# Where two engines load the expert number of a tile, in the expert stage of a two-layer kernel

## The chip, the core and the metric

The kernel runs on one core of one Trainium2 chip. The metric is the device time of one execution in microseconds (us). The kernel before takes 2217.26 us, the median of three runs (2217.25, 2217.26 and 2218.76 us). A core has five engines that work side by side: TensorE (PE, matrix products), VectorE (DVE), ScalarE (ACT), GpSimd (POOL) and SyncE (SP). Each has its own list of instructions and a sequencer that reads them in order. They wait for each other by semaphores. Data moves between HBM and SBUF by 16 DMA engines.

## The reference, cut to what matters

Two layers, each an attention and a feed-forward part with modulated layer norms around them, on x of 2048 tokens by 512 channels. The change lies in the feed-forward part of the first layer, a mixture of 64 experts. Each token goes to its 8 best experts, some of them rerouted by a similarity table. A routed pair (token, expert) is multiplied by that expert's two weight matrices:

```
x = hidden_states.reshape(-1, h)                  # 2048 x 512
top_val, top_idx = lax.top_k(probs, TOP_K)        # 8 of 64 experts a token
...
xs = x[tok]                                       # 16384 rows, sorted by expert
gu = lax.ragged_dot(xs, jnp.swapaxes(gate_up_proj, 1, 2), group_sizes)
gate, up = jnp.split(gu, 2, axis=-1)
hact = jax.nn.silu(gate) * up                     # 192 columns
y = lax.ragged_dot(hact, jnp.swapaxes(down_proj, 1, 2), group_sizes)
out = jnp.zeros_like(x).at[tok].add(y * w[:, None])
```

Everything is computed in 32-bit floats on TensorE in this stage.

## The kernel before, in words

The program is a row of stages with a barrier between them: modulation, attention of layer 0, routing, experts, attention of layer 1, feed-forward of layer 1. The expert stage (lines 1081 to 1350) is the one that changes.

The routed pairs are laid out in tiles of 128 rows, all rows of one tile belonging to one expert. The number of tiles depends on the data, so the stage is a loop that runs over two tiles at a time and ends by a test of a register. The table `tile_expert` in SBUF, on one partition, holds the expert number of each tile.

Every engine runs the same schedule of turns. In `turn(before, g, after)` three tiles are in flight: the tile `g` in the middle, the one before it and the one after it.

- POOL fetches the 128 token rows of a tile from `h_moe` in HBM by an indirect DMA (line 1175, the gather), about two turns before PE transposes them, and adds the 128 result rows of a finished tile to `x_sum` in HBM by another (line 1164, the scatter).
- PE does, in this order in a turn: two transposes of the hidden rows of the tile before (line 1202, after a wait for `hidden_done`), the gate and up product of tile g (line 1211, four products of 384 columns against the expert's weights), four transposes of the token rows of the tile after (line 1220), and the down product of the tile before (line 1228).
- ACT copies hidden transposes (line 1242), computes silu of the gate half (line 1247) and copies the transposed token rows (line 1252).
- DVE multiplies silu, the routing weight and the up half into `hidden` (line 1315, which raises `hidden_done`), then copies two small columns for the tile after (lines 1321 and 1322: the slot numbers for a later gather, and the routing weight, which is read from the row at column C plus the expert number; it raises `w_read`), then scales the finished rows (lines 1327 and 1328, which raises `y_out`). In the first 30 turns of the loop it also does a slice of other work behind every second turn.
- SP keeps a ring of four experts' weights filled.

PE needs the expert number of tile g to address the weights of the gate and up product, and that of the tile before for the down product. DVE needs that of the tile after for line 1322. In the kernel before, PE does this for tile g as the first thing of its turn (line 1196) and for the tile before right ahead of line 1228 (line 1224); DVE does it as the first thing of its turn (line 1309).

Of the kernel before, what the change touches and what calls it, by code (L numbers as in the profile page):

```python
# [29 lines left out]
E = 64  # L30
# [57 lines left out]
def wait_tile(eng, sem, per, tile, k=None):  # L88

    if isinstance(tile, int) and tile < 0:  # L90
        return
    eng.wait_ge(sem, tile * per + (per if k is None else k))

def shift(tile, by):

    return tile + by
# [11 lines left out]
def adaln_two_layers(nc, a, out):  # L109
    ctx = ExitStack()  # L110
    with ctx:
        def sb(name, shape, dt=F32):
            return ctx.enter_context(nc.sbuf_tensor(name, shape, dt))
# [39 lines left out]
        tile_expert = sb("tile_expert", [1, SLOTS + 2], I32)  # L153
# [69 lines left out]
        with ExitStack() as ph, nc.Block() as block:  # L223
# [16 lines left out]
            @block.sync  # L240
            def _(sp):
                sp.dma_start(cols, a["c_cols"][:, 0]).then_inc(c_in, 16)
                w = a["L0_wmod"].rearrange("(k p) (j n) -> j p k n", p=P, j=6)
                for j in range(6):
                    sp.dma_start(wm[:, j], w[j]).then_inc(wm_in[j], 16)
# [55 lines left out]
        with ExitStack() as ph, nc.Block() as block:  # L301
# [74 lines left out]
            def schedule(turn):  # L376

                tile = lambda t: t if 0 <= t < NT else None
                block = lambda b: b if 0 <= b < NB else None
                for m in range(-3, NT + 3):  # L380
                    turn(g=block((m + 3) // 2) if m % 2 else None, f=None if m % 2 else block(m // 2 + 1),
                         s=tile(m), p=tile(m - 1), w=tile(m - 2), z=tile(m - 3))
# [698 lines left out]
        with ExitStack() as ph, nc.Block() as block:  # L1081
# [110 lines left out]
            @block.tensor  # L1192
            def _(pe):
                def turn(before, g, after):
                    if g is not None:
                        e_g = pe.value_load(tile_expert[0:1, bass.ds(g[0], 1)], min_val=0, max_val=E - 1)
                    if before is not None:
                        t, b, _ = before
                        wait_tile(pe, hidden_done, 1, t)
                        wait_tile(pe, hT_out, 1, shift(t, -2))  # L1200
                        for n in range(2):
                            mm = nc.tensor.transpose(psum[4 + b][0:FH, n * P:(n + 1) * P], hidden[:, b, n * FH:(n + 1) * FH], ident[:])  # L1202
                        mm.then_inc(hT_mm, 1)
                    if g is not None:
                        t, b, _ = g
                        e = e_g
                        wait_tile(pe, xT_out, 1, t)
                        wait_tile(pe, hidden_done, 1, shift(t, -2))
                        pe.wait_ge(experts_ready, e + 1)
                        for k in range(KC):  # L1210
                            mm = nc.tensor.matmul(psum[2 + b][:, 0:2 * FI], xgT[:, b, k],  # L1211
                                                  up_ring[:, bass.ds((e % RING) * UPW + k * 2 * FI, 2 * FI)],
                                                  start=(k == 0), stop=(k == KC - 1))
                        mm.then_inc(gu_mm, 1)
                    if after is not None:
                        t, b, half = after
                        wait_tile(pe, x_in[b], 16, half)
                        wait_tile(pe, xT_out, 1, shift(t, -2))
                        for k in range(KC):
                            mm = nc.tensor.transpose(psum[b][:, k * P:(k + 1) * P], xg[:, b, k * P:(k + 1) * P], ident[:])  # L1220
                        mm.then_inc(xT_mm, 1)
                    if before is not None:
                        t, b, _ = before
                        e = pe.value_load(tile_expert[0:1, bass.ds(t, 1)], min_val=0, max_val=E - 1)
                        wait_tile(pe, hT_out, 1, t)
                        wait_tile(pe, y_out, 1, shift(t, -2))
                        for n in range(2):
                            mm = nc.tensor.matmul(psum[6 + b][:], hiddenT[:, b, n],  # L1228
                                                  down_ring[:, bass.ds((e % RING) * DOWNW + n * C, C)],
                                                  start=(n == 0), stop=(n == 1))  # L1230
                        mm.then_inc(y_mm, 1)
                pe.sem_inc(y_mm, 1)
                schedule(pe, turn)

            @block.scalar
# [20 lines left out]
            def _(dve):  # L1256
# [48 lines left out]
                    st.did(tt(x, x, cols(down_scale[:], n).unsqueeze(1).to_broadcast([P, FT, COLS]), ALU.mult))  # L1305

                def turn(before, g, after):
                    if after is not None:
                        e = dve.value_load(tile_expert[0:1, bass.ds(after[0], 1)], min_val=0, max_val=E - 1)
                    if g is not None:  # L1310
                        t, b, _ = g
                        wait_tile(dve, gate_done, 1, t)
                        wait_tile(dve, hT_mm, 1, shift(t, -2))
                        wait_tile(dve, w_read, 1, t)
                        nc.vector.scalar_tensor_tensor(hidden[:, b], gate_act[:, b], row_w[:, b:b + 1], psum[2 + b][:, FI:2 * FI],  # L1315
                                                       ALU.mult, ALU.mult).then_inc(hidden_done, 1)
                    if after is not None:
                        t, b, half = after
                        wait_tile(dve, x_in[b], 16, half)
                        wait_tile(dve, hidden_done, 1, shift(t, -2))  # L1320
                        nc.vector.tensor_copy(st_tok[:, b], column(shift(t, 2)))
                        nc.vector.tensor_copy(row_w[:, b:b + 1], xg[:, b, bass.ds(e + C, 1)]).then_inc(w_read, 1)  # L1322
                    if before is not None:
                        t, b, half = before
                        wait_tile(dve, y_mm, 1, t, 2)
                        wait_tile(dve, y_added[b], 16, shift(half, -1))
                        nc.vector.tensor_copy(st_dst[:, b], column(t))  # L1327
                        nc.vector.tensor_tensor(y[:, b], psum[6 + b][:], mod[:, 0, 5], ALU.mult).then_inc(y_out, 1)  # L1328
                def sure(turn):
                    with dve.Fori(1, NT) as i:  # L1330
                        st.loop(i - 1, DVE_M)
                        even(turn, i)
                        odd(turn, i)
                        finish_mod(i - 1)
                    st.end(NT - 1)
                    with dve.Fori(NT, SURE) as i:
                        n = i - NT
                        st.loop(n, DVE_W)
                        even(turn, i)
                        transform_low(n)  # L1340
                        odd(turn, i)
                        transform_high(n)
                    st.end(NT - 1)
# [884 lines left out]
```

## Time and profile before

| | |
|---|---|
| median of three runs | 2217.26 us |
| the profiled execution, its own time | 2218.76 us |
| its span, first to last instruction | 2216.9 us |
| PE busy | 2003.4 us, 90% of the span |
| DVE, ACT, POOL busy | 1003.7, 742.1, 734.7 us |
| expert stage | from about 398 to 1206 us of the span |
| granted TensorE clock, mean of the span | 0.953 |

The profile is one execution of the program. Its page gives busy times of engines over the span, the same in 40 slices, the DMA queues, the chain of work that ended last, and the costliest groups of instructions. Starts in the timeline are in microseconds from the first instruction. PE is the stream of matrix products and PEld the stream of weight loads that goes with it; a 32-bit product shows as two records. The names "PEldq" and "DVEq" mark steps of an engine's sequencer, such as register loads: these are not counted as busy, and their starts are shown to a tenth of a microsecond only. The idle time of an engine that another work hides costs nothing.

### The profile page before, as it was taken

Reading aid. Unit: us, or ns where it says so; the run is one execution under the profiler, and the core shown is the slowest. Engines: PE = TensorE matmul, PEld = TensorE weight load, DVE = VectorE, ACT = ScalarE, POOL = GpSimd, SP = SyncE. Lnnn points to the kernel's source line nnn. Section 1 sums busy time; section 2 is a strip of 40 time slices with the busy share of each in tenths; the row PEclk is TensorE's granted clock in tenths of the full one; section 3 lists DMA queues with packets and bytes.
Section 4 is the critical chain, followed back from the end, with each engine's and each line's share of the span. In section 5 each row is a group of like instructions: output and inputs, shape, how many; then the busy total and the mean of one; then the engine's idle time right before and its main releaser. Section 6 shows DMA issues by size and latency. Waiting matters only on the chain. (4 is left out here: it accounts for less than half of the span.)

```text
span 2216.9 us, 38693 instructions
## 1 busy us (share of the span) xinstructions
PE 2003.4 (90%) x11188; PEld 1317.8 (59%) x11189; DVE 1003.7 (45%) x3238; ACT 742.1 (33%) x1747; POOL 734.7 (33%) x668
## 2 busy tenths in 40 slices
PE   4799869899999999999997389999949999999998
PEld 1666644455555555555554156666527878788787
DVE  2467658343555322222222366766524453443432
ACT  0233227222222222222222067777713332323221
POOL 1144320354555455545554354544121101011000
PEclk8799979999999999999999689999969999999999
DMA  6222522688878788888885311000012121121210
GB/s 234 100 79 82 177 93 77 151 220 207 198 181 202 186 181 219 217 214 195 212 218 97 110 33 33 29 27 4 1 48 67 58 86 58 58 85 58 84 67 20
DMA packets 107128, 258.55 MB, mean 117 GB/s; under 512 B 25488, under 2 KB 29200, under 8 KB 106896
## 3 DMA queue, kind: packets, MB, share of 16 engines
q1 hardware_dynamic: 68240, 163.61, 23.1%
q0 software_dynamic: 35552, 88.63, 20.0%
q10 hardware_dynamic: 3232, 4.95, 0.6%
q8 instruction: 63, 1.03, 0.2%
q14 instruction: 41, 0.34, 0.1%
HBM read 196.55 MB, written 59.54 MB: 116 GB/s over the span
## 5 line engine op out<-in xcount | busy, mean ns | idle before, releaser
L1211 PE MATMUL bank<-arena 128*128 x1272 | 440.0, 489 | 1.6 <-ACT arena L1252 0.9
L1164 POOL DMA_INDIRECT x_sum<-arena x158 | 254.4, 1610 | 185.3 <-DVE arena L1328 162.2
L1211 PEld LDWEIGHTS bank<-arena 128*128 128x128 f32 x1272 | 229.8, 191 | 132.9 <-issue 7.1
L1228 PE MATMUL bank<-arena 96*128 x632 | 299.0, 595 | 3.3 <-issue 3.2
L1175 POOL DMA_INDIRECT arena<-h_moe,arena x158 | 155.7, 986 | 223.6 <-DVE arena L1322 215.1
L1924 PE MATMUL bank<-x_hi,w_hi 128*128 128x512 f32 x512 | 200.9, 392 | 6.0 <-DVE x_lo L2057 6.0
L1315 DVE SCALAR_TENSOR_TENSOR arena<-arena,bank 128x192 f32<-128x192 f32 x159 | 66.0, 415 | 309.9 <-ACT arena L1247 309.9
L1924 PE MATMUL bank<-x_hi,w_lo 128*128 128x512 f32 x512 | 199.4, 389 | 0.0
L1924 PE MATMUL bank<-x_lo,w_hi 128*128 128x512 f32 x512 | 199.2, 389 | 0.0
L1247 ACT ACTIVATE arena<-bank 128x192 f32<-128x192 f32 x159 | 52.7, 331 | 359.4 <-PE bank L1211 359.4
L1228 PEld LDWEIGHTS bank<-arena 96*128 96x128 f32 x632 | 107.2, 190 | 82.6 <-issue 82.5
L2137 DVE SCALAR_TENSOR_TENSOR ffn_arena<-bank,ffn_arena,mod 128x512 f32<-128x512 f32 x64 | 48.1, 751 | 221.2 <-PE bank L1924 174.3
L1242 ACT COPY arena<-bank 96x256 f32<-96x256 f32 x158 | 58.2, 368 | 224.5 <-PE bank L1202 224.5
L1524 ACT ACTIVATE arena<-arena 128x256 f32<-128x256 f32 x256 | 127.2, 504 | 11.0 <-DVE arena L1731 10.7
L1905 POOL TENSOR_TENSOR ffn_arena<-ffn_arena,neg_half 128x1 f32<-128x1 f32 x16 | 8.8, 548 | 360.1 <-DVE ffn_arena L2071 360.1
L1327 DVE COPY arena<-slot_rows 128x1 int32 (+1 forms) x158 | 24.3, 154 | 211.0 <-PE bank L1228 202.0
L1220 PEld LDWEIGHTS bank<-ident,arena 128*128 128x128 f32 x640 | 79.8, 142 | 63.3 <-issue 27.5
L1924 PEld LDWEIGHTS bank<-x_hi,w_hi 128*128 128x128 f32 x512 | 96.1, 188 | 29.0 <-issue 4.8
L1924 PEld LDWEIGHTS bank<-x_hi,w_lo 128*128 128x128 f32 x512 | 96.1, 188 | 20.3
L1924 PEld LDWEIGHTS bank<-x_lo,w_hi 128*128 128x128 f32 x512 | 96.2, 188 | 19.4
L1328 DVE TENSOR_TENSOR arena<-bank,mod 128x512 f32<-128x512 f32 x158 | 107.6, 681 | 0.0
L1220 PE MATMUL bank<-ident,arena 128*128 128x128 f32 x640 | 96.9, 274 | 11.0 <-DMA arena<-h_moe,slot_rows 8.4
(329 smaller groups left out, 3506.1 us busy)
## 6 DMA issues: line engine op xcount, KB each, us to landing
arena<-in_moe_up SPq DMA_DIRECT2D x64, 768.0 KB, 6.3
ffn_arena<-in_ffn_up SPq DMA_DIRECT2D x64, 512.0 KB, 3.3
arena<-in_moe_down SPq DMA_DIRECT2D x64, 384.0 KB, 7.7
arena<-in_L_wmod SPq DMA_DIRECT2D x12, 1024.0 KB, 6.8
x_sum<-route SPq DMA_DIRECT2D x18, 256.0 KB, 2.9
x_res<-in_L_attn_x SPq DMA_DIRECT2D x1, 4096.0 KB, 17.9
h_moe<-arena SPq DMA_DIRECT2D x16, 256.0 KB, 2.1
x_sum<-x_res SPq DMA_DIRECT2D x16, 256.0 KB, 2.4
```

What stands on the lines that cost most here:

```text
L1164: nc.gpsimd.indirect_dma_start(out=x_sum[b], out_offset=bass.IndirectOffsetOnAxis(ap=st_dst[:, b], axis=0), in_=y[:, b], in_offset=None, c ...
L1175: nc.gpsimd.indirect_dma_start(out=xg[:, b], out_offset=None, in_=h_moe, in_offset=bass.IndirectOffsetOnAxis(ap=slots, axis=0)).then_inc(x ...
L1211: mm = nc.tensor.matmul(psum[2 + b][:, 0:2 * FI], xgT[:, b, k], up_ring[:, bass.ds((e % RING) * UPW + k * 2 * FI, 2 * FI)], start=(k == 0) ...
L1220: mm = nc.tensor.transpose(psum[b][:, k * P:(k + 1) * P], xg[:, b, k * P:(k + 1) * P], ident[:])
L1228: mm = nc.tensor.matmul(psum[6 + b][:], hiddenT[:, b, n], down_ring[:, bass.ds((e % RING) * DOWNW + n * C, C)], start=(n == 0), stop=(n == 1))
L1242: nc.scalar.copy(hiddenT[:, b], psum[4 + b][0:FH, 0:2 * P].rearrange("p (n q) -> p n q", n=2)).then_inc(hT_out, 1)
L1247: nc.scalar.activation(gate_act[:, b], psum[2 + b][:, 0:FI], ACT.Silu).then_inc(gate_done, 1)
L1315: nc.vector.scalar_tensor_tensor(hidden[:, b], gate_act[:, b], row_w[:, b:b + 1], psum[2 + b][:, FI:2 * FI], ALU.mult, ALU.mult).then_inc( ...
L1328: nc.vector.tensor_tensor(y[:, b], psum[6 + b][:], mod[:, 0, 5], ALU.mult).then_inc(y_out, 1)
L1524: nc.scalar.activation(some, some, ACT.Exp, bias=nmx[:, t % 2, n:n + 1], scale=-1.0, accum_out=esum[:, t % 2, n:n + 1]).then_inc(exp_done, 1)
L1924: mm = nc.tensor.matmul(bank, x, y, start=(n == 0), stop=(n == len(passes) - 1))
L2137: nc.vector.scalar_tensor_tensor(inner, up_bank[:], scales[:, 1, f:f + 1], gate_act[:, b], ALU.mult, ALU.mult).then_inc(inner_done, 1)
```

## The change

On both engines the load of the expert number moves from the start of the turn to the place where the number is first used. On PE it is now behind the two transposes of the tile before and ahead of the waits and products of tile g. On DVE it is now behind the product of line 1315 and ahead of the waits and copies for the tile after. No other line changes, the same numbers are loaded, and no buffer, semaphore or DMA is added or removed.

```
@@ PE, turn(before, g, after) @@
-                    if g is not None:
-                        e_g = pe.value_load(tile_expert[0:1, bass.ds(g[0], 1)], min_val=0, max_val=E - 1)
                     if before is not None:
                         t, b, _ = before
                         wait_tile(pe, hidden_done, 1, t)
...
                         mm.then_inc(hT_mm, 1)
                     if g is not None:
                         t, b, _ = g
-                        e = e_g
+                        e = pe.value_load(tile_expert[0:1, bass.ds(t, 1)], min_val=0, max_val=E - 1)
                         wait_tile(pe, xT_out, 1, t)
                         wait_tile(pe, hidden_done, 1, shift(t, -2))
                         pe.wait_ge(experts_ready, e + 1)
@@ DVE, turn(before, g, after) @@
-                    if after is not None:
-                        e = dve.value_load(tile_expert[0:1, bass.ds(after[0], 1)], min_val=0, max_val=E - 1)
                     if g is not None:
                         t, b, _ = g
                         wait_tile(dve, gate_done, 1, t)
...
                                                        ALU.mult, ALU.mult).then_inc(hidden_done, 1)
                     if after is not None:
                         t, b, half = after
+                        e = dve.value_load(tile_expert[0:1, bass.ds(t, 1)], min_val=0, max_val=E - 1)
                         wait_tile(dve, x_in[b], 16, half)
                         wait_tile(dve, hidden_done, 1, shift(t, -2))
```

In the program's order on PE, in the second turn of the loop's body, this stands before. A semaphore carries the name of its first user in another stage: "mod_out" is here `hidden_done`, "setup_pool_steps" is `hT_out`, "c_done" is `xT_out` and "c_in" is `experts_ready`. "ISA" and "REGISTER_ALU" are register steps.

```order
L1228 MATMUL bank<-arena 128x512
L1196 ISA
L1196 TENSOR_LOAD tile_expert
L1196 ISA x2
L1202 MATMUL bank<-ident,arena 96x128 [waits setup_pool_steps,mod_out]
L1202 MATMUL bank<-ident,arena 96x128
L92 REGISTER_ALU
L1209 REGISTER_ALU [waits mod_out,c_done]
L1211 ISA [waits c_in]
L1211 MATMUL bank<-arena 128x384
```

The same place on PE in the changed kernel, whose line numbers are two to three lower there:

```order
L1226 MATMUL bank<-arena 128x512
L1200 MATMUL bank<-ident,arena 96x128 [waits setup_pool_steps,mod_out]
L1200 MATMUL bank<-ident,arena 96x128
L1204 ISA
L1204 TENSOR_LOAD tile_expert
L1204 ISA x2
L92 REGISTER_ALU
L1207 REGISTER_ALU [waits mod_out,c_done]
L1209 ISA [waits c_in]
L1209 MATMUL bank<-arena 128x384
```

The load and its register steps have moved from ahead of the instruction that waits for `hidden_done` to behind it, and stand directly ahead of the first gate and up product.

On DVE, in the same turn, this stands before ("a_o_out" is `gate_done`, "a_pT_mm" is `x_in`, "wm_in0" and "a_o_mm" are `y_added` and `y_mm`):

```order
L1309 ISA
L1309 TENSOR_LOAD tile_expert
L1309 ISA x2
L1315 SCALAR_TENSOR_TENSOR arena<-arena,bank 128x192 [waits a_o_out,setup_dve_steps,mod_mm]
L1321 ISA [waits mod_out,a_pT_mm]
L1321 COPY arena<-slot_rows 128x1
L1322 ISA
L1322 COPY arena<-arena 128x1
```

And in the changed kernel:

```order
L92 REGISTER_ALU
L1311 SCALAR_TENSOR_TENSOR arena<-arena,bank 128x192 [waits a_o_out,setup_dve_steps,mod_mm]
L1315 ISA
L1315 TENSOR_LOAD tile_expert
L1315 ISA x2
L1318 ISA [waits mod_out,a_pT_mm]
L1318 COPY arena<-slot_rows 128x1
L1319 ISA
L1319 COPY arena<-arena 128x1
```

The load has moved from ahead of the instruction that waits for silu to between it and the two small copies, of which the second raises `w_read`.

## Rows read from the trace of the kernel before

**Rows 1.** The page, busy us (share of the span) and instructions of each engine.

```profile
PE 2003.4 (90%) x11188; PEld 1317.8 (59%) x11189; DVE 1003.7 (45%) x3238; ACT 742.1 (33%) x1747; POOL 734.7 (33%) x668
```

**Rows 2.** Busy time by stretch: length, PE, PEld, DVE, ACT, POOL, clock, DMA share, GB/s.

```profile
398.00:1206.00 808.00, 798.12 (x2853) 448.49 (x2854) 282.80 (x1104) 203.73 (x476) 407.02 (x314) 1.00 0.83 196
```

**Rows 3.** Timeline of two turns: start, us, engine, line, operation [idle before <-releaser].

```profile
803.25 1.57 POOL L1164 DMA_INDIRECT x_sum<-arena  x1 [1.16 <-DVE arena L1328]
...
804.51 1.88 PE L1228 MATMUL bank<-arena 96*128 x4
804.64 0.41 DVE L1315 SCALAR_TENSOR_TENSOR arena<-arena,bank 128x192 f32<-128x192 f32 x1 [2.21 <-ACT arena L1247]
...
806.00 0.99 POOL L1175 DMA_INDIRECT arena<-h_moe,arena  x1 [1.17 <-DVE arena L1322]
...
806.35 2.23 PEld L1211 LDWEIGHTS bank<-arena 128*128 128x128 f32 x8
806.46 2.74 PE L1211 MATMUL bank<-arena 128*128 x8
...
806.61 0.68 DVE L1328 TENSOR_TENSOR arena<-bank,mod 128x512 f32<-128x512 f32 x1
...
808.10 1.58 POOL L1164 DMA_INDIRECT x_sum<-arena  x1 [1.12 <-DVE arena L1328]
...
809.47 1.88 PE L1228 MATMUL bank<-arena 96*128 x4
809.60 0.41 DVE L1315 SCALAR_TENSOR_TENSOR arena<-arena,bank 128x192 f32<-128x192 f32 x1 [2.31 <-ACT arena L1247]
...
811.31 2.23 PEld L1211 LDWEIGHTS bank<-arena 128*128 128x128 f32 x8
```

**Rows 4.** PE sequencer by line, one turn: count, ns min/median/max, first and last start.

```profile
L1196 PEldq FUSED_REGOPS  x2: 42/96/151, 807.5 to 808.0; - x2
L1196 PEldq TENSOR_LOAD <-tile_expert x1: 312/312/312, 807.6 to 807.6; - x1
...
L1209 PEldq ALU_OP  x1: 32/32/32, 805.4 to 805.4; - x1
...
L1211 PEldq FUSED_REGOPS  x4: 46/46/96, 805.5 to 806.0; - x4
```

**Rows 5.** DVE sequencer, line 1309, one turn.

```profile
L1309 DVEq FUSED_REGOPS  x2: 57/124/190, 743.7 to 744.1; - x2
L1309 DVEq TENSOR_LOAD <-tile_expert x1: 314/314/314, 743.8 to 743.8; - x1
```

**Rows 6.** Loads of lines 1196 and 1309 over the stage, from 398 us.

```profile
L1196 PEldq TENSOR_LOAD <-tile_expert x158: 296/304/995, 398.9 to 1199.0; - x158
...
L1309 DVEq TENSOR_LOAD <-tile_expert x158: 299/305/610, 403.7 to 1203.1; - x158
```

**Rows 7.** Four single loads of these lines, three on PE, one on DVE.

```profile
L1196 PEldq TENSOR_LOAD <-tile_expert x1: 298/298/298, 606.7 to 606.7; - x1
...
L1196 PEldq TENSOR_LOAD <-tile_expert x1: 863/863/863, 463.9 to 463.9; - x1
...
L1196 PEldq TENSOR_LOAD <-tile_expert x1: 966/966/966, 514.5 to 514.5; - x1
...
L1309 DVEq TENSOR_LOAD <-tile_expert x1: 578/578/578, 993.1 to 993.1; - x1
```

**Rows 8.** Timeline of POOL: the scatter ahead of each of these four loads.

```profile
604.78 1.76 POOL L1164 DMA_INDIRECT x_sum<-arena  x1 [0.55 <-issue]
...
461.75 1.57 POOL L1164 DMA_INDIRECT x_sum<-arena  x1 [0.74 <-issue]
...
512.15 1.57 POOL L1164 DMA_INDIRECT x_sum<-arena  x1 [0.75 <-DVE arena L1328]
...
990.38 1.57 POOL L1164 DMA_INDIRECT x_sum<-arena  x1 [2.06 <-issue]
```

**Rows 9.** Gathers of line 1175 over the stage: us from issue to landing.

```profile
DMA to landing us min/median/max: 3.4/5.6/8.4
```

More of the change, by code:

```diff
@@ L1194, in turn @@
                 def turn(before, g, after):
-                    if g is not None:
-                        e_g = pe.value_load(tile_expert[0:1, bass.ds(g[0], 1)], min_val=0, max_val=E - 1)
                     if before is not None:
@@ L1205, in turn @@
                         t, b, _ = g
-                        e = e_g
+                        e = pe.value_load(tile_expert[0:1, bass.ds(t, 1)], min_val=0, max_val=E - 1)
                         wait_tile(pe, xT_out, 1, t)
@@ L1307, in turn @@
                 def turn(before, g, after):
-                    if after is not None:
-                        e = dve.value_load(tile_expert[0:1, bass.ds(after[0], 1)], min_val=0, max_val=E - 1)
                     if g is not None:
@@ L1318, in turn @@
                         t, b, half = after
+                        e = dve.value_load(tile_expert[0:1, bass.ds(t, 1)], min_val=0, max_val=E - 1)
                         wait_tile(dve, x_in[b], 16, half)
```

## The prediction

> **What bounds the kernel now.** I read the page first: PE is busy for 2003 of 2217 us [rows 1]. The busy times by stretch come next, because the change touches the expert stage alone: from 398 to 1206 us PE is busy for 798 of 808 us, at the full granted clock, and DVE and ACT for 283 and 204 us [rows 2]. POOL (407 us) and the DMA engines (a share of 0.83) come second. So only what adds to PE's own row of products can change the time. The timeline of two turns shows that row: line 1228 starts at 804.51 and again at 809.47, one turn of 4.96 us, in which each group follows the last without a gap [rows 3]. The stage has 158 such turns, 158 x 4.96 = 784 us; about 20 us of the 808 are lost already, in some twenty turns whose token rows land late. The page counts a sequencer's register steps as nothing, so what matters here has to be read from its rows: whether the sequencer is ahead of the products. Now it is far ahead: it loads the number for the next turn at 807.6 us, while PE is in the middle of line 1211, and then waits for `hidden_done` with the load behind it [rows 3, 4].
>
> **PE, the step behind the wait.** The block of four steps takes from 807.5 to about 808.25 us, 0.75 us [rows 4]. Its new place is behind `hidden_done`. DVE raises that at the end of line 1315, 804.64 + 0.41 = 805.05 us. Today the register steps of line 1211 come at 805.5, and its first weight load could follow some 0.15 us later (an estimate: a step and a push); PE reaches that weight load only at 806.35 [rows 3, 4]. The cover is 806.35 - 805.65 = 0.70 us, against 0.75 that is added. In the other turn of the pair, `hidden_done` comes at 810.01 and the weight load at 811.31, 1.30 us later where it was 1.30 before [rows 3], but the sequencer has one step fewer to do, about 0.1 us. So with a load of 0.30 us the cover is used up: 0.05 us shows in every first turn and nothing in the second, 79 x 0.05 = 4 us in all. This is the price of the move by itself, with a bound of 0 below and 158 x 0.15 = 24 us above, if my 0.15 is twice as long.
>
> **What the load itself takes there.** The median is 304 ns, but the longest took 995 [rows 6]. I looked for what the long ones share. There are 23 loads over 450 ns on the two engines, and every one starts between 1.96 and 3.0 us after a scatter of line 1164 started. Of the 21 loads that start 2.0 to 2.9 us after one, only one is short (355 ns). Four examples, start of the load less start of the scatter: 606.7 - 604.8 = 1.9 us, 298 ns; 463.9 - 461.75 = 2.15, 863 ns; 514.5 - 512.15 = 2.35, 966 ns; and on DVE, 993.1 - 990.4 = 2.7, 578 ns [rows 7, 8]. The last three end 3.0 to 3.3 us after the scatter's start, so it looks like a load that is held until something of the scatter is over. I do not know what that is; it takes no part in the sum beyond these durations. The kernel before keeps its regular loads out of this window: the one at 807.6 starts 4.4 us behind the scatter of 803.25 [rows 3, 4].
>
> The changed kernel puts one in. The new load starts two short steps behind `hidden_done`, 0.2 to 0.3 us: line 1209, which now comes right behind the transposes, stands at 805.4, 0.35 behind 805.05 [rows 3, 4]. With 0.25 the load starts at 805.3 in the one turn, 2.05 us behind the scatter of 803.25, and at 810.2 in the other, 2.1 behind 808.10. There the cases say 0.75 to 0.86 us instead of 0.30, so 0.45 to 0.55 us more on an uncovered path. PE's turn grows by that, and since the scatter follows from line 1228, which comes before the stall, the next load then starts later in the window, at about 2.5: between the cases at 2.35 (966 ns) and 2.7 (578 ns), both over at 3.3, that is 0.8 us, again 0.5 more. The pattern feeds itself.
>
> **DVE.** Its load now runs while line 1315 executes: the sequencer passes on as soon as that instruction starts. The block takes 0.7 us, from 743.7 to 744.4 [rows 5], so the two copies are done some 0.6 us later than today and `w_read` with them. Behind them DVE waits for line 1228 of PE anyway (1328 starts at 806.61, 1.56 us behind `hidden_done` [rows 3]), so `y_out` stays. POOL's gather waits for `w_read`: from 806.00 it moves to 806.6, ends at 807.6 and is still out of the way of the scatter at 808.10 [rows 3]. Its rows land 0.6 us later. The DVE load itself starts 1.6 us behind a scatter while turns are 4.96 us long, outside the window, but at 2.1 when they are 5.45. Then it is long too, `w_read`, gather and scatter come about 0.45 us later, and PE's load falls back to 1.9 to 2.0 behind its scatter, where it is short or nearly so. So turns with 0.5 to 0.6 us more alternate with some of 0.1 to 0.2. Walking eight turns with the durations above gives 0.48, 0.49, 0.60, 0.38, 0.12, 0.58, 0.39 and 0.16 us, a mean of 0.40.
>
> In the 30 turns that follow DVE's other work, today's load stands uncovered ahead of line 1315; its going moves `hidden_done` forward there. PE did not wait for it, so nothing is gained, and these turns become like the others.
>
> **Weighed against a rule.** The trace has the sequencer's next step only after `hidden_done`: line 1209's step is at 805.4, line 1315 ends at 805.05, though PE has been behind for two microseconds [rows 3, 4]. The Trainium skill (Perfetto Trace Analysis, Tensor Engine Instruction) says that a tensor instruction is pushed into a wait queue, its semaphores are waited for there, and the sequencer is at once ready for the next one. By that the new load would run ahead of `hidden_done` as the old one did, and the change would cost nothing. The trace speaks against it for this place; what is left of it is the case of no change below.
>
> **The sum.** 158 turns x 0.40 = 63 us; about 3 us come back where late token rows find PE later too. So +60 us on the profiled execution, 2218.8 + 60 = 2279; its time stood 1.5 us above the median of the runs, so the median to expect is 2277. Both ends: a mean of 0.20 a turn, if the load leaves the window in every second turn, gives 32 us; 0.70, if every load takes 0.97, gives 110.
>
> **The rivals.**
> - Loads stay short, rows come late. If the long loads have another cause than the scatter, the 4 us of cover remain, and the gather that comes 0.6 us later. A gather lands 5.6 us after its issue in the median and 8.4 at most [rows 9]; today some twenty turns wait for one, and each would wait 0.6 us longer, 12 us. Sum +16 us, 2233, between +5 and +28. For it: the DMA share of 0.83. Against it: all 23 long loads sit behind a scatter.
> - Nothing changes. The cover of 0.70 us is as good as the 0.75, or the sequencer runs past the wait, and gathers land in time: 2217, within 4 us. For it: the two numbers are within my estimate of a step.
> - Faster. 20 of today's 23 long loads are on PE, most of them at line 1196 in the turns where token rows were late and the sequencer had lost its lead; there the load holds back the two transposes and the product. If the new place takes it out of the window in these turns while the cover holds in all others, 17 turns x 0.5 us come back: 2217 - 8 = 2209. It decides if the load starts less than 1.95 us behind the scatter; I have it at 2.05 and 2.1.
>
> **Chances.** Long loads in most turns 0.58; short loads and late rows 0.20; no change 0.13; faster 0.09. A run of this kernel tells a change from none at about 0.2%, 4.4 us. The second case gives a little of its chance to no change. So slower 0.76, same 0.15, faster 0.09. The range reaches from the second case's lower middle, +8 us, to the upper end of the first: 2225 to 2322. The likeliest case's own range is 2249 to 2322.
>
> **What would show it.** In the profile of the changed kernel: the turn in the middle of the stage should be 5.2 to 5.5 us instead of 4.96, with idle time of PE between line 1202's and 1211's successors only; the median of PE's first load should be 0.5 to 0.9 us and that of line 1224's successor still 0.30; these loads should start 1.9 to 2.7 us behind a scatter. Where they are 0.30 in the median and start in that window, the cause that I read into the 23 loads is wrong. Where the first load starts before `hidden_done`, the rule is right. DVE's new load should start within line 1315, and the gather 0.5 to 1.1 us later behind `hidden_done` than today's 0.95. The stages before 398 and behind 1206 us should take the same time to within 2 us. The prediction is wrong if the stage takes less than 830 us.

## The result and the profile after

The changed kernel takes 2274.36 us (median of four runs, 2269.54 to 2277.73), the kernel before 2217.4 us in the same rounds: a ratio of 1.0254, 95% interval 1.0231 to 1.0276. That is +57 us; 2277 was forecast. The profiled execution took 2271.91 us, its span is 2270.1 us. The expert stage is not moved out of its place: its 158 turns, from the first product of the first to that of the last, take 858 us where they took 804 (worked out from the records of line 1209, before 1211), and the stages ahead and behind are the same to 1.5 us. So the whole loss is 54 us of this stage, 0.34 us a turn.

The page of the changed kernel (busy us, then a costly group: busy, mean ns, and idle time before it with its cause) and the busy times of the stage (length, PE, PEld, DVE, ACT, POOL, clock, DMA share, GB/s):

```profile
span 2270.1 us, 38924 instructions
...
PE 2031.7 (89%) x11188; PEld 1319.8 (58%) x11189; DVE 1026.1 (45%) x3238; ACT 742.7 (33%) x1747; POOL 735.3 (32%) x668
...
L1209 PE MATMUL bank<-arena 128*128 x1272 | 452.0, 499 | 29.5 <-issue 26.9
...
398.00:1262.00 864.00, 827.98 (x2856) 450.52 (x2854) 305.72 (x1108) 204.50 (x476) 406.22 (x314) 1.00 0.78 183
```

The gate and up product, line 1209 now, has 29.5 us of idle time ahead of it, nearly all put down to "issue", which means that the engine waited for nothing that the profile shows; the sequencer's rows below say what it was. Before, the same group had 1.6 us:

```profile
L1211 PE MATMUL bank<-arena 128*128 x1272 | 440.0, 489 | 1.6 <-ACT arena L1252 0.9
```

The rest of the loss hides in "busy" (828 us of the stage where it was 798), since the ends of products are modelled. Against [rows 2] the clock stays at 1.00, and the DMA share falls from 0.83 to 0.78, as the same data take longer. The loads themselves, which answer to [rows 6] (count, ns min/median/max), and one of them with the scatter ahead of it:

```profile
L1204 PEldq TENSOR_LOAD <-tile_expert x158: 297/652/1077, 402.8 to 1253.9; - x158
L1222 PEldq TENSOR_LOAD <-tile_expert x158: 296/302/421, 404.2 to 1255.9; - x158
L1315 DVEq TENSOR_LOAD <-tile_expert x159: 300/314/1112, 402.3 to 1258.7; - x159
...
L1204 PEldq TENSOR_LOAD <-tile_expert x1: 1075/1075/1075, 870.4 to 870.4; - x1
...
868.16 1.57 POOL L1164 DMA_INDIRECT x_sum<-arena  x1 [1.10 <-DVE arena L1325]
```

PE's moved load takes 652 ns in the median where it took 304. The one that did not move, line 1222, stays at 302. The example starts 870.4 - 868.2 = 2.3 us behind a scatter and is over 3.35 us behind it. Of the 156 loads of PE that follow a scatter 108 take over 450 ns, and each of these starts between 1.9 and 3.1 us behind the start of the scatter; DVE has 55 of 157, all in the same window. (These counts, and those below, are worked out from the records of the single loads and scatters.) The turn around the example, from the timeline:

```profile
869.63 1.88 PE L1226 MATMUL bank<-arena 96*128 x4
869.76 0.41 DVE L1311 SCALAR_TENSOR_TENSOR arena<-arena,bank 128x192 f32<-128x192 f32 x1 [2.42 <-ACT arena L1245]
...
871.35 0.38 PE L1200 MATMUL bank<-ident,arena 128*96 128x128 f32 x2
...
871.78 0.99 POOL L1175 DMA_INDIRECT arena<-h_moe,arena  x1 [2.04 <-DVE arena L1319]
872.30 2.23 PEld L1209 LDWEIGHTS bank<-arena 128*128 128x128 f32 x8 [0.81 <-issue]
872.30 2.84 PE L1209 MATMUL bank<-arena 128*128 x8 [0.56 <-issue]
873.22 1.57 POOL L1164 DMA_INDIRECT x_sum<-arena  x1 [0.46 <-issue]
```

`hidden_done` comes at 869.76 + 0.41 = 870.17; the load starts right behind it and holds the sequencer until 871.5; the weight load of line 1209 comes 2.13 us behind `hidden_done` where it came 1.30 [rows 3]. The gather starts 1.6 us behind `hidden_done` (median of the turns behind the 30 with other work on DVE: 1.73, before 1.00), and the scatter 5.06 us behind the last one, where the median turn is 5.43: the scatters do not come at even distances.

### The profile page after: what moved, and what is told of

Its sections match the earlier page's. It is cut to its first block and busy times, and to the rows that moved or that the text cites. A ratio compares the mean times of both kernels' runs of the same rounds, so it can differ in the third digit from the quotient of the medians.

```text
span 2270.1 us, 38924 instructions
## 1 busy us (share of the span) xinstructions
PE 2031.7 (89%) x11188; PEld 1319.8 (58%) x11189; DVE 1026.1 (45%) x3238; ACT 742.7 (33%) x1747; POOL 735.3 (32%) x668
## 3 DMA queue, kind: packets, MB, share of 16 engines
q0 software_dynamic: 35552, 88.63, 19.9%
## 5 line engine op out<-in xcount | busy, mean ns | idle before, releaser
L1209 PE MATMUL bank<-arena 128*128 x1272 | 452.0, 499 | 29.5 <-issue 26.9
L1728 DVE CUSTOM_DVE_ANT_0 arena<-bank,mask 128x272 f32<-128x272 f32 x256 | 96.7, 434 | 18.4 <-PE bank L1582 18.4
```

What stands on the lines that cost most here:

```text
L1728: nc.vector.tensor_tensor_reduce(slot(t, c)[:, r], psum[r][:, 0:KEYS1], mask1[:, kind], -1.0, 3e38, ALU.add, ALU.min, accum_out=nmx[:, t % ...
```

## The experiments

Eleven kernels were run. The first four take the change apart and take the supposed cause away.

**PE's move alone.** DVE's load stays first in its turn.

```
  before + on PE only:
-   e_g = pe.value_load(tile_expert[0:1, bass.ds(g[0], 1)], ...)   # first in the turn
-   e = e_g
+   e = pe.value_load(tile_expert[0:1, bass.ds(t, 1)], ...)        # behind the transposes
```

> Only PE's load is moved behind the two transposes; DVE loads first as in the kernel before. Theory (loads that start 1.95 to 3.0 us after the start of a scatter are held until about 3.3 us after it): the PE load starts 2.05 to 2.1 us after a scatter and, as DVE no longer moves the scatter back in some turns, it stays in the window in nearly every turn: PE loads 0.6 to 0.9 us in the median, ratio 1.025 to 1.04 (+55 to +90 us). Rival, late token rows: w_read and the gather are as early as before, so only the used-up cover of 0.05 to 0.15 us a turn is left: +4 to +20 us, ratio under 1.01, loads 0.30 us.

Measured: 2270.77 us, ratio 1.0243 (1.0210 to 1.0277). The load and PE's waits in the stage:

```profile
L1204 PEldq TENSOR_LOAD <-tile_expert x159: 296/734/1112, 391.9 to 1251.3; - x159
...
PE bank L1209 <- issue: 34.9, 88, 0.8
PE bank L1209 <- ACT arena L1250: 0.5, 1, 0.5
PE bank L1226 <- issue: 0.2, 1, 0.2
```

This alone costs nearly as much as the whole change. PE's products wait for no row of token data. 135 of 156 loads take over 450 ns, more than in the full change, as expected; the ratio is just under the 1.025 to 1.04 expected, because the turn settles at 5.40 us, where more than half of the loads start 2.5 us or more behind the scatter and so are held for less time.

**DVE's move alone.** PE's load stays first in its turn.

```
  before + on DVE only:
-   e = dve.value_load(tile_expert[0:1, bass.ds(after[0], 1)], ...)   # first in the turn
+   e = dve.value_load(tile_expert[0:1, bass.ds(t, 1)], ...)          # behind the product of line 1313
```

> Only DVE's load is moved behind the product that raises hidden_done; PE loads first as in the kernel before. Theory: the DVE load starts about 1.6 us after a scatter and stays short (0.30 us), w_read and the gather come 0.6 us later, PE keeps its lead: ratio 0.998 to 1.003. Rival, late token rows: gathers 0.6 us later make each of the twenty stalled turns 0.6 us longer and add others: +8 to +20 us, ratio 1.004 to 1.009.

Measured: 2261.22 us, ratio 1.0209 (1.0178 to 1.0240). My theory is refuted here, and its rival was too cheap by more than half. PE's waits in the stage, DVE's and PE's loads, and one stalled turn of the timeline:

```profile
PE bank L1220 <- DMA arena<-h_moe,arena: 19.9, 33, 1.2
PE bank L1228 <- issue: 13.9, 40, 0.8
...
L1317 DVEq TENSOR_LOAD <-tile_expert x160: 299/305/881, 396.5 to 1246.3; - x160
L1196 PEldq TENSOR_LOAD <-tile_expert x159: 296/303/833, 397.3 to 1239.3; - x159
...
883.77 0.42 PEld L1220 LDWEIGHTS bank<-ident,arena 128*128 128x128 f32 x4 [1.55 <-DMA arena<-h_moe,arena]
883.77 0.66 PE L1220 MATMUL bank<-ident,arena 128*128 128x128 f32 x4 [0.94 <-DMA arena<-h_moe,arena]
...
884.78 1.98 PE L1228 MATMUL bank<-arena 96*128 x4 [0.36 <-issue]
```

Nearly all loads are short. What happens is that the gather starts 1.72 us behind `hidden_done` in the median, 0.72 later than before, and the token rows now come late in 42 of 158 turns (turns over 5.4 us; before 20). A stalled turn loses twice: PE waits for the rows ahead of the transposes, and then again behind them, for the load of line 1224 that the sequencer can only start once the transposes are out. All other turns are at 4.96. Together 844 - 158 x 4.96 = 60 us are lost in stalls, 1.4 a stalled turn, against 20 us before, 1.0 each.

**A small delay ahead of the scatter.**

```
  change + on POOL, ahead of each scatter from tile 2 on:
+   nc.gpsimd.tensor_tensor(pad[:, b:b + 1], neg_half[:], neg_half[:], ALU.add)   # 128x1
```

> The changed kernel with one more operation of POOL on a 128x1 tile (about 0.55 us) ahead of each scatter from tile 2 on, so that the scatter starts about 0.55 us later and the PE load only 1.5 us behind it. Theory: loads leave the window and fall back to 0.30 us; what is left is the cover of 0.05 to 0.15 us a turn: ratio to before 1.002 to 1.012, though POOL has more to do. Rival, a load is slow because of where it stands in PE's list (behind transposes, with products in flight) or of DVE's load beside it: the loads stay at 0.6 to 0.7 us and the ratio at 1.025.

Measured: 2275.2 us, ratio 1.0267 (1.0239 to 1.0296). It did not do what it was made for. The added operation takes 0.22 us and not 0.55, and the scatter starts only 0.10 us later behind `y_out` (0.92 us in the median, 0.82 without it), so the loads start behind the scatters about as before. They stay at 635 ns. Nothing follows for or against the rival.

```profile
L1185 POOL TENSOR_TENSOR arena<-neg_half x4: 192/222/225, 862.1 to 879.0; 128x1 f32<-128x1 f32 x4
...
L1209 PEldq TENSOR_LOAD <-tile_expert x159: 296/635/1146, 394.2 to 1258.6; - x159
```

**No scatter.** The results of the experts are not added to the output.

```
  change, in add_rows of POOL:
-   nc.gpsimd.indirect_dma_start(out=x_sum[b], ..., in_=y[:, b], ..., compute_op=ALU.add).then_inc(y_added[b], 16)
+   pool.sem_inc(y_added[b], 16)
```

> The changed kernel without the 158 scatters of the expert stage (their semaphore is raised by POOL itself, so the expert results are left out of the output). Theory: no load is over 0.45 us, the turn falls to 4.96 to 5.1 us, the total to 2215 to 2235 us. Rival, the load is held by the gather's preparation on POOL or by the weight loads of SP: these are still there and long loads stay in 50 or more of 158 turns.

Measured, one execution: 2206.44 us beside 2219 for the kernel before, and below the 2215 to 2235 expected. Loads on PE and DVE:

```profile
L1203 PEldq TENSOR_LOAD <-tile_expert x159: 296/303/321, 392.5 to 1191.6; - x159
...
L1314 DVEq TENSOR_LOAD <-tile_expert x160: 299/305/329, 391.5 to 1196.1; - x160
```

Not one of 319 loads is over 329 ns, with gathers and weight loads in place. Without a scatter there is no long load. The run also isolates the price of the move by itself, as no load is held and no row is late: the median turn is 5.06 us where a turn with full cover has 4.96, and the 158 turns take 798 us against 784 at 4.96, 14 us, of which the first turn alone has 1.4.

That it is faster than the kernel before has a reason that the expectation left out: the twenty late turns are nearly gone too (4 turns over 5.4 us), though the gather starts 0.7 us later behind `hidden_done`. The rows land sooner when no scatter moves data beside them, 3.5 us behind the issue in the median where it was 5.6 [rows 9]:

```profile
DMA to landing us min/median/max: 3.3/3.5/7.2
```

The next three ask what in the scatter holds a load, and whether the cause can be moved.

**A longer delay ahead of the scatter.**

```
  change + on POOL, ahead of each scatter from tile 2 on:
+   nc.gpsimd.tensor_tensor(pad[:, b], mod[:, 0, 4, 0:2 * P], mod[:, 0, 4, 0:2 * P], ALU.add)   # 128x256
```

> The changed kernel with an operation of POOL on a 128x256 tile (about 0.8 us) ahead of each scatter from tile 2 on; the 128x1 operation of the run before this took only 0.22 us and hardly moved the scatter. Theory: the scatter starts about 0.7 us later, the PE load 1.4 to 1.8 us behind it instead of 2.1 to 2.7, two thirds of the PE loads or more are short (0.30 us), and the loss by held loads falls from 44 to under 20 us; what stays is the cover (10 us) and the late token rows, which then cost up to the 42 us that DVE's move cost by itself, so the total need not fall. Rival, the place in PE's list makes the load slow: its median stays at 0.65 us.

Measured: 2286.62 us, ratio 1.0319 (1.0288 to 1.0350). The operation takes 0.65 us. Loads that start 1.0 to 1.9 us behind a scatter grow from 21 to 50 and are all short; 86 of 156 are still long, so my "two thirds short" was wrong, and the median stays at 598 ns.

```profile
L1185 POOL TENSOR_TENSOR arena<-mod 128x256 f32<-128x256 f32 x72 | 46.6, 647 | 5.4 <-DVE arena L1330 3.9
...
L1209 PEldq TENSOR_LOAD <-tile_expert x159: 297/598/1144, 393.0 to 1271.5; - x159
```

The median alone would speak for the rival, that the place in PE's list makes the load slow. The single loads do not: at the same place they take 0.30 us when they start 1.0 to 1.9 us behind a scatter (50 of 50 under 360 ns) and 0.94 to 0.99 in the median at 2.1 to 2.5. The operation also moved the scatter less than it takes itself: the scatter starts 1.20 us behind `y_out` in the median where it was 0.82, so 0.38 us later and not 0.7, and the median distance of a load to its scatter falls only from 2.41 to 2.23 us. That is why most loads stay in the window.

**The scatter writes and does not add.** A token's experts overwrite each other in the output.

```
  change, in add_rows:
-   in_offset=None, compute_op=ALU.add).then_inc(y_added[b], 16)
+   in_offset=None).then_inc(y_added[b], 16)
```

> The changed kernel with the scatter writing its rows instead of adding them (results of a token's experts overwrite each other). Theory A, a load is held by POOL's own step that ends a scatter (the descriptors, whatever the DMA does): same share of long loads, window 1.95 to 3.0 us, ends at 3.3. Theory B, by the DMA engines' work on the added rows: the window is shorter or gone, fewer than a third of the PE loads over 0.45 us.

**The scatter adds half of each row.** The other 256 columns are left out.

```
  change, in add_rows:
-   out=x_sum[b], ...                                   in_=y[:, b]
+   out=x_sum[b].rearrange("r (h c) -> (r h) c", h=2)   in_=y[:, b, 0:C // 2]
```

> The changed kernel with the scatter adding only the first 256 of 512 columns of each row, into a part of the same buffer (half of the expert results is left out). Theory A, POOL's own step holds the load: still 128 rows, so the window and the ends at 3.3 us stay. Theory B, the data moved hold it: half the bytes, the longest loads fall from 1.0 to about 0.65 us and end by 2.8 us after the scatter's start.

Measured, one execution each: 2233.12 us with plain writes and 2231.34 us with half rows, beside 2215 for the kernel before. PE's loads of the two, in this order:

```profile
L1204 PEldq TENSOR_LOAD <-tile_expert x159: 297/455/1072, 391.1 to 1215.0; - x159
```

```profile
L1204 PEldq TENSOR_LOAD <-tile_expert x159: 298/412/748, 398.9 to 1215.8; - x159
```

With half the bytes the longest load falls from 1077 to 748 ns. Loads that start 2.3 to 2.5 us behind the scatter took 871 ns in the median in the changed kernel and ended at 3.3; they take 366 here and end at 2.8. POOL issues the same 128 rows in both, and its own instruction takes the same 1.57 us. So the hold goes with the data that the scatter moves and not with POOL's step alone: theory B in its point on half rows.

With plain writes the window also moves, but to both sides: loads of PE at 1.5 to 1.9 us are long now (544 ns in the median of 24), and those past 2.3 are short in the median (308 ns over 49 loads, 12 of them still over 450). Half of the loads are over 450 ns, more than the third that theory B had set. The profile has the reason for the shift. POOL's own instruction for the scatter is shorter, in the changed kernel and with plain writes:

```profile
L1164 POOL DMA_INDIRECT x_sum<-arena x156: 1569/1576/1963, 410.3 to 1251.3; - x156
...
L1164 POOL DMA_INDIRECT x_sum<-arena x158: 972/989/1252, 406.1 to 1224.1; - x158
```

Counted from the end of that instruction the two windows are nearly one: the long loads of both engines start 0.36 to 1.36 us behind it in the changed kernel and 0.35 to 1.56 with plain writes, and end 1.7 us behind it in the median in both; with half rows they start 0.35 to 0.83 us behind it and end at 1.1. So the hold does not need the adding, and its length goes with the bytes of a row. What exactly in the transfer holds the register load no run shows.

The last four are about the stalls by late token rows.

**The load for the down product earlier, on the kernel before.**

```
  before, on PE:
    mm.then_inc(gu_mm, 1)
+   e_b = pe.value_load(tile_expert[0:1, bass.ds(before[0], 1)], ...)
    ... wait for x_in, four transposes
-   e = pe.value_load(tile_expert[0:1, bass.ds(t, 1)], ...)
+   e = e_b
```

> The kernel before with one load more moved up on PE: the expert number for the down product is loaded behind the gate and up product, ahead of the wait for the token rows, instead of behind the transposes of these rows; the load for tile g stays first in the turn. Theory: in the twenty turns where token rows come late, 0.75 us of register steps leave the path from the rows' landing to the down product; of the 0.4 to 0.9 us that PE now idles behind these transposes most goes: 5 to 12 us faster, ratio 0.994 to 0.998, all other turns 4.96 us as before. Rival: the load now falls 2.8 to 3.0 us after a scatter and is held, or the stall only moves to the step for the next tile: ratio 0.999 to 1.002.

Measured: 2205.93 us, ratio 0.9955 (0.9938 to 0.9972), 10 us faster than the kernel before. PE's waits in the stage name no "issue" at all, and the moved load is often a little long, at no cost, since it is covered:

```profile
PE bank L1222 <- DMA arena<-h_moe,arena: 4.3, 6, 0.9
...
L1216 PEldq TENSOR_LOAD <-tile_expert x158: 297/360/802, 401.7 to 1187.4; - x158
```

Turns over 5.4 us fall from 20 to 7, and the 158 turns take 792 us instead of 804.

**DVE's copies ahead of its product, on the kernel before.**

```
  before, on DVE: the block "if after is not None" (lines 1321, 1322) ahead of "if g is not None" (line 1315)
```

> The kernel before with DVE's two small copies for the tile after (the second raises w_read) ahead of the product that raises hidden_done, instead of behind it; all loads as before. It is DVE's move the other way round: the gather then starts 0.5 to 0.9 us earlier instead of 0.6 later. Theory (DVE's move costs by late token rows, and these cost 20 us already before): the twenty stalled turns shrink in number and length, 8 to 18 us faster, ratio 0.992 to 0.997. Rival, the rows come late because the DMA engines are full and not because the gather starts late: then an earlier start brings nothing, 0.999 to 1.001, and the cost of DVE's move was in its load.

Measured: 2212.62 us, ratio 0.9982 (0.9971 to 0.9994), 4 us faster. The gather starts 0.40 us behind `hidden_done` instead of 1.00. Turns over 5.4 us go from 20 to 15 only. So 0.6 us earlier brings 4 us, and 0.7 later costs 46. The sign is right, the size a third of the middle of what was expected; the interval misses the theory's 0.997 and reaches the rival's 0.999. The gathers' time from issue to landing explains part of it: the median goes from 5.6 us [rows 9] to 6.1, so in the median most of the earlier start is spent on a slower landing.

```profile
DMA to landing us min/median/max: 3.4/6.1/8.7
```

**Both together.** The two edits above.

> Both the copies first on DVE and the load for the down product ahead of the wait for token rows on PE. Theory: both attack the same 20 us of stalls, so together they give 12 to 20 us, ratio 0.991 to 0.995, and the median turn is 4.96 us with fewer than eight turns over 5.15. Rival: what the load's move left was not late rows; then the ratio stays at 0.9955.

Measured: 2204.91 us, ratio 0.9948 (0.9931 to 0.9966), three turns over 5.4 us. It is the fastest kernel here by its median, but not clear of the one with the early load alone.

**DVE's move with the load for the down product earlier.**

```
  DVE's move alone + the edit on PE of the early load
```

> DVE's load moved behind its product as in the change, and PE's load for the down product moved ahead of the wait for token rows; PE's first load stays first. Theory: the forty turns with late rows remain, each with 0.2 to 1.2 us of waiting for them, but the 0.45 us behind the transposes goes: ratio 1.009 to 1.014 where DVE's move alone gave 1.021. Rival, DVE's move costs something else than late rows: the ratio stays at 1.018 to 1.022.

Measured: 2232.08 us, ratio 1.0075 (1.0051 to 1.0099), where DVE's move alone had 1.0209. PE's waits in the stage:

```profile
PE bank L1222 <- DMA arena<-h_moe,arena: 18.1, 32, 1.4
...
PE bank L1202 <- issue: 1.5, 8, 0.2
```

The 13.9 us of "issue" behind the transposes are gone, and the waiting for rows is what it was (18.1 against 19.9 us). The ratio is under the 1.009 to 1.014 expected, though its interval reaches in. The early load gains 10 us without DVE's move as well, so the cost of DVE's move is to be counted from that kernel: 1.0075 against 0.9955, 27 us, where it was 46. So some 19 of the 46 us that DVE's move costs were paid through the load of line 1224, which the change does not touch.

## Why the prediction was right, point by point

- **The cover on PE.** This term was mis-sized, and it stayed within the 0 to 24 us given. Forecast 0.05 us in every first turn, none in the second, 4 us. Measured without scatters: 0.10 us in the first kind of turn and 0.01 to 0.02 in the second, in the median, and 13 us over the stage, as some turns lose more. My 0.15 us from the register step to the weight load was right: 0.145. In the first kind of turn the block costs 0.78 us and not 0.75, and the cover is 0.69 and not 0.70 (worked out from the records: the weight load of the gate and up product comes 1.39 us behind `hidden_done`, before 1.29, and its register step stood 0.46 behind it).
- **The load in the window behind the scatter.** The term that decides. Forecast 0.5 to 0.9 us in the median, measured 0.652; none long without a scatter, measured. The loads were to start 1.9 to 2.7 us behind a scatter: 97 of 156 do, 22 start earlier and 37 later, and all 108 long ones start between 1.9 and 3.1. The excess over before is 0.634 - 0.360 = 0.27 us in the mean over all turns, 43 us, where 0.40 a turn and 63 us were forecast. Loads sat in the short ranges at both ends of the window more often than my eight turns had it (48 of 156 were short).
- **DVE's load and the scatter's shift.** The load starts within line 1311, the gather comes 0.73 us later (0.6 forecast), and a third of DVE's loads fall in the window. The effect was as told: PE has fewer long loads with DVE's move (108) than without (135).
- **Late token rows.** This step failed. I took twenty stalled turns at 0.6 us more, 12 us, and then only as a rival; for DVE's move by itself I then expected nothing. It costs 46 us by itself: 42 turns instead of 20 stall, and each loses 1.4 us. In the changed kernel this hardly shows. PE's stream of weight loads waits for rows for 8.5 us there, for 6.5 before and for 43.5 with DVE's move alone, in this order:

```profile
PEld bank L1218 <- DMA arena<-h_moe,arena: 8.5, 18, 0.9
...
PEld bank L1220 <- DMA arena<-h_moe,arena: 6.5, 8, 1.5
...
PEld bank L1220 <- DMA arena<-h_moe,arena: 43.5, 40, 1.8
```

  A likely reason is that two turns of 5.4 us give a gather 0.9 us more before its rows are needed; no run changes the turn's length alone. The two costs do not add: 54 and 46 us apart, 56 together (ratios 1.0243, 1.0209, 1.0254, of 2217 us).
- **The rule weighed.** The Trainium skill (Perfetto Trace Analysis, Tensor Engine Instruction) would let the sequencer pass the waiting transposes at once. None of the 158 loads behind a `hidden_done` starts ahead of the end of line 1311: they start 0.05 to 1.49 us behind it (median 0.26). In the turn shown it is 870.4 against 870.17; there a register step carries the wait, so that it says little on the rule. The same holds for the turn of 805.4 from which the prediction argued. In the other turn of the pair the transposes' own instruction carries the wait, and there the load starts at 876.1, line 1311 ending at 875.96, while the transposes' weight load itself starts at 876.71:

```profile
875.55 0.41 DVE L1311 SCALAR_TENSOR_TENSOR arena<-arena,bank 128x192 f32<-128x192 f32 x1 [3.14 <-ACT arena L1245]
...
L1204 PEldq TENSOR_LOAD <-tile_expert x1: 412/412/412, 876.1 to 876.1; - x1
...
876.71 0.13 PEld L1200 LDWEIGHTS bank<-ident,arena 128*96 128x96 f32 x1 [0.24 <-issue]
```

  In the 81 turns of this kind the sequencer's next step comes 0.05 us behind `hidden_done` in the median. The measurement decides against the rule at this place.
- **The sum.** 43 us of held loads and 13 us of cover make 56, against 54 measured in the stage; the forecast of 60 was made of 63 + 0 - 3. That it came so close is in part luck: one term was too large, and the 4 us of cover had been worked out and did not enter the sum. The upper end of the range, 2322, is a few us under what its own terms give (2217 + 110 = 2327, or 2324 with the 3 us off).
- **The rival with short loads** is refuted by the loads; **no change** and **faster** by the time.

## What to carry to other kernels

A register load costs nothing while the sequencer is ahead of its engine. Behind the wait that frees the critical work its 0.75 us count as far as the engine's queued work does not cover them: here 0.10 us in every second turn, and 0.3 us a turn more once the load itself was held. So load ahead of waits, and above all ahead of the waits that are sometimes late. That goes for loads that look covered in the regular turn as well: line 1224's load was covered in 138 turns, and moving it ahead of the wait for rows gave 10 us. Price a delay of a prefetch by what happens to its latest arrivals: here 0.7 us later doubled the number of stalled turns.

## What the runs showed of the hardware

- A register load from SBUF takes 0.30 us, but up to 1.2 us (1.189 in the kernel with DVE's copies first) when it starts in a window behind POOL's instruction for an indirect DMA that scatters 128 rows of 2 KB from SBUF, on PE and on DVE alike. In all twelve traces with a scatter no load over 450 ns starts less than 0.35 us behind the end of that instruction. With adding scatters (instruction 1.57 us) the window opens 1.93 us behind its start, and held loads end at 3.3 in the median and at 3.6 at the latest in the changed kernel; with plain writes (0.99 us) it opens at 1.38. With rows of 1 KB the held loads end at 2.7 in the median and at 3.0 at the latest; without the scatter there are none, with the gathers still in place.
- Token rows that a gather fetches land 5.6 us behind its issue in the median in the kernel before and 3.5 in the one without scatters.
- Two ways of losing time at one place can hide each other: held loads and late rows cost 54 and 46 us apart and 56 together.
- What in the transfer holds the load is open. The reading of the rows from SBUF would fit all four cases (adding, plain, half rows, none); that is argued, not shown.
- Open too is why the rows come late in every fourth turn once the gather starts 0.7 us later.
